# Rotation by a lane shuffle in attention, and a redistributed expert layer, in a two-layer kernel on one core

### What is the reference?

```python
x = x + attention(_ln_c(x), Wq, Wk, Wv, Wo)         # 8 heads of 32, 1024 tokens per image
t = tokens(x); t = t + experts(_ln_t(t), layer 0)
x = x + conv3x3_int8(_ln_c(x), rhs)
t = tokens(x); t = t + experts(_ln_t(t), layer 1)
# in attention
def rotate_every_two(x):
    x1 = x[..., ::2]; x2 = x[..., 1::2]
    return jnp.stack((-x2, x1), axis=-1).reshape(x.shape)
qr = q * cos + rotate_every_two(q) * sin             # the same for k
# in experts: graph attention over 1,048,576 edges gives scores and two gates per token
h = x_flat @ W_gat; a_src = (h * att_src).sum(-1); a_dst = (h * att_dst).sum(-1)
...
for ei in range(4):
    hh = gelu(x @ W1[ei] + b1[ei]); out = out + g[..., None] * (hh @ W2[ei] + b2[ei])
```

### Which lines change?

Attention computes one product per projection; VectorE multiplies it by the signed sine, waits, multiplies it by the cosine, and swaps neighbouring lanes of the sine part by a shuffle, ahead of GpSimd's sum. In the expert layer the head weights are held in the array (32 columns for four tiles side by side), the result is copied and transposed; the square root of the next block is taken ahead of the pair work; expert weights and cleared tables are sent from GpSimd's queue; 44 pairs are in front, 16 in the loop and 4 direct, which read their tokens from a buffer of their own (td), loaded in front; the tail's later bias fills come one step later.

```diff
 def rotate(what, hq, i):
-    dve.tensor_tensor(t1[:, :], bank[:, 0, :], c, ALU.mult)
-    dve.tensor_tensor(t2[:, :], bank[:, 1, :], s, ALU.mult).then_inc(s_ring[slot(what, i)], 1)
+    dve.tensor_tensor(t2[:, :], bank[:, 0, :], s, ALU.mult).then_inc(s_mid, 1)
+    dve.wait_ge(s_mid, at(8, done + 1))
+    dve.tensor_tensor(t1[:, :], bank[:, 0, :], c, ALU.mult).then_inc(s_ring[slot(what, i)], 1)
+    dve.stream_shuffle(t2[:, :], t2[:, :], SWAPPED).then_inc(s_swap, 1)
...
 def project(what, hq, i):
-    for s in range(2):
-        for k in range(KK):
-            ins = pe.matmul(ps[slot(what, i)][:, s, :], wt[:, 2 * (i // 2) + s, k, P * hq:P * hq + P],
+    for k in range(KK):
+        ins = pe.matmul(ps[slot(what, i)][:, 0, :], wt[:, i // 2, k, P * hq:P * hq + P],
...
-DIRECT = 8
-PRE_PAIRS = PAIRS - 24
+DIRECT = 4
+PRE_PAIRS = PAIRS - 20
-PRE_NODES = (0, 0, 0, 1, 1, 1, 2, 2, 2, 2, 2, 2, 2, 2, 2, 2)
-PRE_ROUND = 8
+PRE_NODES = (0, 0, 0, 2, 2, 2, 2, 2, 2, 2, 2, 2, 2, 2, 2, 2)
+PRE_ROUND = 9
-PRE_LISTS = 33
-PRE_LATE = 10
-PRE_OPEN = 5
-PRE_UNIT = 13
+PRE_LISTS = 35
+PRE_LATE = 11
+PRE_OPEN = 10
+PRE_UNIT = 14
...
-            sp.dma_start(w1[:, :, :, :], w["w1"]).then_inc(s_w, 16)
-            sp.dma_start(w2[:, :, :, :], w["w2"]).then_inc(s_w, 16)
...
+            pool.dma_start(w1[:, :, :, :], w["w1"]).then_inc(s_w, 16)
+            pool.dma_start(w2[:, :, :, :], w["w2"]).then_inc(s_w, 16)
...
 def heads(b):
-    for t in range(MTT):
-        for c in range(KK):
-            ins = pe.matmul(h_node[:, t, :], xnT[:, b % 2, c, P * t:P * t + P], wg[:, c, :],
+    for c in range(KK):
+        for t in range(MTT):
+            ins = pe.matmul(h_cols[HEADS * t:HEADS * t + HEADS, :], wg[:, c, :], xnT[:, b % 2, c, P * t:P * t + P],
...
+def heads_by_row(b):
+    pe.wait_ge(s_hTs, b + 1)
...
+    pe.transpose(ps_h[:, 0:P], hT[:, :], ident[:, :]).then_inc(s_h, 1)
...
 # ScalarE, blocks of nodes
+            deviation(0)
             for b in range(NBLK):
-                act.wait_ge(s_ve, b + 1)
-                act.activation(sd[:, :], ve[:, :], ACT.Sqrt).then_inc(s_sd, 1)
...
+                if b + 1 < NBLK:
+                    deviation(b + 1)
...
+            act.dma_start(td[:, :, :].rearrange("p k l -> p (k l)"),
+                          tT[STORED, :, :, :].rearrange("p k l -> p (k l)")).then_inc(s_td, 16)
...
 # ScalarE, after the loop over windows
-            for k in range(2):
-                act.wait_ge(s_t[k], n * (16 * BL // 2) + 16 * (BP // 2 + 1))
-                act.sem_inc(s_go, 1)
-                load_tokens(BP + BL + k)
```

More of the change, by code:

```diff
@@ L56 @@
 NPAIR = NQ // 2
+SWAPPED = [i ^ 1 for i in range(32)]
 def bank_pairs():
@@ L110, in attention_layer @@
         sin = sb("sin", [P, L])
-        wt = sb("wt", [P, 6, KK, C])
+        wt = sb("wt", [P, 4, KK, C])
         ident = sb("ident", [P, P])
@@ L153, in attention_layer @@
         s_proj, s_rot, s_vps, s_vc = (sem(k) for k in ("proj", "rot", "vps", "vc"))
+        s_mid, s_swap = sem("mid"), sem("swap")
         s_sc, s_a, s_av, s_den, s_sum, s_pow = (sem(k) for k in ("sc", "a", "av", "den", "sum", "pow"))
@@ L234, in rotated @@
                     pool.wait_ge(s_ring[slot(what, i)], drained(what, i))
+                    pool.wait_ge(s_swap, at(8, 4 + 4 * (1 - hq) + i + 1))
                     to = (qr, kr)[i // 2]
@@ L452, in centre_values @@
                     dve.wait_ge(s_wt, 16)
-                    wv = wt[:, 4, :, :].rearrange("p k (h d) -> p (k h) d", d=KD)
+                    wv = wt[:, 2, :, :].rearrange("p k (h d) -> p (k h) d", d=KD)
                     dve.tensor_reduce(vsum[:, :], wv, AX.X, ALU.add).then_inc(s_csum, 1)
@@ L545, in project @@
                     pe.wait_ge(s_ring[slot(what, i)], free(what, i))
-                    for s in range(2):
-                        for k in range(KK):
-                            ins = pe.matmul(ps[slot(what, i)][:, s, :], wt[:, 2 * (i // 2) + s, k, P * hq:P * hq + P],
-                                            xnT[:, k, HALF * (i % 2):HALF * (i % 2) + HALF], start=(k == 0), stop=(k == KK - 1))
+                    for k in range(KK):
+                        ins = pe.matmul(ps[slot(what, i)][:, 0, :], wt[:, i // 2, k, P * hq:P * hq + P],
+                                        xnT[:, k, HALF * (i % 2):HALF * (i % 2) + HALF], start=(k == 0), stop=(k == KK - 1))
                     ins.then_inc(s_proj, 1)
@@ L557, in values @@
                             ins = pe.matmul(ps[slot("v", i)][:, r // 2, C * (r % 2):C * (r % 2) + C], xnT[:, k, P * t:P * t + P],
-                                            wt[:, 4, k, :], start=(k == 0), stop=(k == KK - 1))
+                                            wt[:, 2, k, :], start=(k == 0), stop=(k == KK - 1))
                     ins.then_inc(s_vps, 1)
@@ L598, in turn @@
                                 ins = pe.matmul(ps[slot("op", i)][:, r // 2, C * (r % 2):C * (r % 2) + C],
-                                                g_t[:, k, P * t:P * t + P], wt[:, 5, k, :], start=(k == 0), stop=(k == KK - 1))
+                                                g_t[:, k, P * t:P * t + P], wt[:, 3, k, :], start=(k == 0), stop=(k == KK - 1))
                         ins.then_inc(s_op, 1)
@@ L637, in attention_constants @@
     phase = (index[:, None] * angle[None, :]).astype(np.float32).astype(np.float64)
-    sign = np.where(np.arange(KD) % 2 == 0, -1.0, 1.0)
+    sign = np.where(np.arange(KD) % 2 == 0, 1.0, -1.0)
     cos = np.tile(np.cos(phase).T, (HPQ, 1))
@@ L660 @@
 HSW = GF + GH
+HEADS = P // 4
 SUMW = GH + GF
@@ L733, in ffn_layer @@
         part = sb("part", [P, 3])
-        wg = sb("wg", [P, KK, GF + 2 * GH])
+        wg = sb("wg", [P, KK, HEADS])
         a_s = sb("a_s", [P, GF])
@@ L762, in ffn_layer @@
         tt = sb("tt", [P, 2, KK, MT])
+        td = sb("td", [P, KK, MT])
         hid = sb("hid", [P, 2, MB, MT])
@@ L809, in ffn_layer @@
             tmp = sb("tmp", [P, MTT, GF])
+            hT = sb("hT", [P, P])
             with ExitStack() as coded:
@@ L879, in ffn_layer @@
         sums = late[:, 0:2 * P]
-        h_node = ps_h[:, 0:MTT * (GF + 2 * GH)].rearrange("p (t f) -> p t f", f=GF + 2 * GH)
+        h_node = ps_h[:, 0:MTT * HEADS].rearrange("p (t f) -> p t f", f=HEADS)
+        h_cols = ps_c[:, P:2 * P]
         hist = ps_h[:, 0:2 * P]
@@ L894, in ffn_layer @@
         s_w = sem("w")
+        s_td = sem("td")
+        s_hT, s_hTs = sem("hT"), sem("hTs")
         s_ident, s_gat_in = sem("ident"), sem("gat_in")
@@ L1047, in _ @@
             pool.memset(zeros[:, :], 0).then_inc(s_mem, 1)
+            pool.dma_start(w1[:, :, :, :], w["w1"]).then_inc(s_w, 16)
+            pool.dma_start(w2[:, :, :, :], w["w2"]).then_inc(s_w, 16)
+            pool.wait_ge(s_mem, 1)
+            pool.dma_start(found[P * JT:P * JT + 1, :], none[:, :]).then_inc(s_none, 16)
             for b in range(NBLK):
@@ L1051, in _ @@
                                hs[:, MTT * b:MTT * b + MTT, :]).then_inc(s_hs, 16)
+                if b % 4 == 3:
+                    pool.dma_start(spots_v[b // 4], blanks).then_inc(s_blanks, 16)
             pool.wait_ge(s_tot, 1)
@@ L1129, in up @@
                             pe.wait_ge(s_w, 32)
-                        wait(s_t[s], m, 16 * BL // 2, 16 * (t // 2 + (2 if m is LAST else 1)))
+                        if m is LAST:
+                            pe.wait_ge(s_td, 16)
+                        else:
+                            wait(s_t[s], m, 16 * BL // 2, 16 * (t // 2 + 1))
                     if 4 * k + q >= 2:
                         wait(s_act, m, 4 * LOOPED, 4 * k + q - 1)
-                ins = pe.matmul(ps_u[q % 2][:, :], w1[:, e, c, P * q:P * q + P], tt[:, s, c, :],
+                ins = pe.matmul(ps_u[q % 2][:, :], w1[:, e, c, P * q:P * q + P], td[:, c, :] if m is LAST else tt[:, s, c, :],
                                 start=(c == 0), stop=(c == KK - 1))
@@ L1184, in heads @@
                 pe.wait_ge(s_xnT, 2 * b + 2)
+                if b == 0:
+                    pe.wait_ge(s_wx, 1)
+                for c in range(KK):
+                    for t in range(MTT):
+                        ins = pe.matmul(h_cols[HEADS * t:HEADS * t + HEADS, :], wg[:, c, :], xnT[:, b % 2, c, P * t:P * t + P],
+                                        start=(c == 0), stop=(c == KK - 1), tile_position=(0, HEADS * t), skip_group_check=True)
+                ins.then_inc(s_hT, 1)
+            def heads_by_row(b):
+                pe.wait_ge(s_hTs, b + 1)
                 if b >= 1:
                     pe.wait_ge(s_hsb, b)
-                else:
-                    pe.wait_ge(s_wx, 1)
-                for t in range(MTT):
-                    for c in range(KK):
-                        ins = pe.matmul(h_node[:, t, :], xnT[:, b % 2, c, P * t:P * t + P], wg[:, c, :],
-                                        start=(c == 0), stop=(c == KK - 1))
-                ins.then_inc(s_h, 1)
```

(32 more changed lines are left out.)

### What did one profiled run look like?

How to read it: one execution, slowest core, us unless ns; L and a number is a source line. 1 busy time by engine, 2 the same in 40 slices (tenths; PEclk the granted TensorE clock), 3 DMA queues, 4 the chain that set the end, 5 groups by cost and what they waited for, 6 DMA issues and landing times. The chain is left out here.

```text
span 3944.3 us, 49916 instructions
## 1 busy us (share of the span) xinstructions
PE 3509.7 (89%) x16818; PEld 2017.0 (51%) x16818; DVE 2891.0 (73%) x6290; ACT 1490.0 (38%) x2073; POOL 1592.0 (40%) x1156
## 2 busy tenths in 40 slices
PE   7999999999994899999978988485899999969987
PEld 2333333333332665657745655364665657745655
DVE  4676676676675888999988337785888999978427
ACT  3565565565561542222223321221542222213321
POOL 4776676676671000028874400100000028774400
PEclk9999999999996899999989999686999999989998
DMA  3010110010004510101133337225511001233337
GB/s 151 12 33 1 33 33 3 31 33 12 22 22 157 186 66 34 38 33 41 45 54 59 137 134 288 89 76 180 185 65 40 33 33 41 45 54 60 142 139 277
DMA packets 150898, 307.24 MB, mean 78 GB/s; under 512 B 24676, under 2 KB 107124, under 8 KB 145540
## 3 DMA queue, kind: packets, MB, share of 16 engines
q1 hardware_dynamic: 98436, 186.07, 13.2%
q10 hardware_dynamic: 27328, 94.51, 6.3%
q0 software_dynamic: 24896, 23.49, 4.4%
HBM read 186.18 MB, written 117.83 MB: 77 GB/s over the span
## 5 line engine op out<-in xcount | busy, mean ns | idle before, releaser
L1133 PE MATMUL l_pu<-l_tt,l_w 128*128 128x512 f32 x2048 | 1008.0, 613 | 61.9 <-ACT l_hid L1338 48.5
L1144 PE MATMUL l_pd<-l_w,l_hid 128*128 128x256 f32 x4096 | 984.8, 383 | 7.1 <-ACT l_hid L1338 7.1
L1144 PEld LDWEIGHTS l_pd<-l_w,l_hid 128*128 128x128 f32 x4096 | 779.0, 192 | 290.9 <-issue 206.8
L1338 ACT ACTIVATE l_hid<-l_pu,l_b 128x512 f32<-128x512 f32 x512 | 349.9, 687 | 1022.9 <-PE l_pu L1133 1016.1
L389 DVE TENSOR_TENSOR at_pr<-at_ps,at_decay 128x1024 f32<-128x1024 f32 x512 | 601.0, 1216 | 183.7 <-PE at_ps L507 182.7
L307 ACT ACTIVATE at_ab<-at_pr 128x1024 f32<-128x1024 f32 x512 | 537.1, 1055 | 439.3 <-DVE at_pr L389 400.5
L253 POOL TENSOR_TENSOR at_ab<-at_ab 128x1024 f32<-128x1024 f32 x256 | 601.1, 2372 | 181.3 <-ACT at_ab L307 181.3
L1133 PEld LDWEIGHTS l_pu<-l_tt,l_w 128*128 128x128 f32 x2048 | 388.3, 197 | 331.9 <-issue 310.4
L1078 POOL DMA_INDIRECT l_g<-hs_rows,l_i_src x336 | 365.9, 1089 | 102.4 <-issue 102.4
L1071 POOL DMA_INDIRECT spots<-l_ad,l_i_row x128 | 175.3, 1370 | 571.5 <-DVEq L1741 533.1
L507 PE MATMUL at_ps<-at_qr,at_kr 32*128 32x512 f32 x2048 | 348.4, 643 | 14.3 <-issue 9.4
(11 more groups left out here) (366 smaller groups left out, 4147.1 us busy)
## 6 DMA issues: line engine op xcount, KB each, us to landing
ys<-l_yst ACTq DMA_DIRECT2D x112, 512.0 KB, 2.7
l_yb<-ys SPq DMA_DIRECT2D x28, 2048.0 KB, 10.3
l_tt<-tT ACTq DMA_DIRECT2D x36, 512.0 KB, 3.5
at_xt<-in_x SPq DMA_DIRECT2D x16, 1024.0 KB, 5.2
l_xt<-x SPq DMA_DIRECT2D x32, 512.0 KB, 4.2
tT<-l_xnT ACTq DMA_DIRECT2D x32, 512.0 KB, 4.6
l_xo<-x SPq DMA_DIRECT2D x28, 512.0 KB, 5.2
x<-at_xt SPq DMA_DIRECT2D x8, 1024.0 KB, 4.3
```

The costliest lines, as they stand in the source:

```text
L1133: ins = pe.matmul(ps_u[q % 2][:, :], w1[:, e, c, P * q:P * q + P], tt[:, s, c, :], start=(c == 0), stop=(c == KK - 1))
L1144: ins = pe.matmul(ps_d[r // 2][:, C * (r % 2):C * (r % 2) + C], hid[:, k % 2, c, P * r:P * r + P], w2[:, k % GE, c, :], start=False, stop= ...
L1338: act.activation(hid[:, k % 2, q, :], ps_u[q % 2][:, :], ACT.Gelu, bias=b1[:, k % GE, q:q + 1]).then_inc(s_act, 1)
```

### How long did it take before?

| | us |
|---|---|
| profiled execution | 3946.03 |
| its span | 3944.3 |
| PE busy | 3509.7 (89%) |
| DVE busy | 2891.0 (73%) |
| ACT busy | 1490.0 (38%) |
| POOL busy | 1592.0 (40%) |
| projections of attention, L548, x512 passes | 242.4 |
| experts, first product, L1133, x2048 passes | 1008.0 |
| experts, second product, L1144, x4096 passes | 984.8 |

### What was expected?

TensorE was taken to set attention's pace (575.90 of 600 us matmul). From 3944.8 us, 90 went for attention and 66 for both expert layers (33 each), giving 3789 us, range 3730 to 3840.

### What happened to the run time?

Faster: a run takes 3.5% less time than it did.

The changed kernel takes 3806.29 us (median of 8 runs, 3803.5 to 3817.01), the kernel before 3944.51 us over 8 runs: a ratio of 0.9654, 95% interval 0.9643 to 0.9665, 138 us less. That lies inside the range, 17 us above the predicted 3789.

The account below looks back on a forecast made before the run.

Parts of the forecast that it names:

- the tail: End of each expert layer: VectorE idles 61.28 us before the first direct pair; claimed 40 us less per layer.
- the halved projection: Attention: dropping half of every projection, the product with lane-swapped weights; attention was put at 90 us less.
- a longer rotation on VectorE: Attention: each of 64 rotations gains a wait and a lane shuffle, 64 us of new vector time.
- the wait: Attention, VectorE between the rotation's two multiplications: claimed perhaps 0.3 us per rotation.
- the shuffle: Attention, VectorE: lane shuffle priced like the neighbouring multiplication of the same size, 0.68 us per rotation.
- the bound: Attention, TensorE: projections cost 242 us over 512 passes, so halving them removes at most 121 us.
- the price in the stage: Attention: about 30 us of the added VectorE time gets through, as the wait falls where projections crowd.
- The rounds: Expert layer: full, 187.24 of 189 us matmul, so their four added quarters of a pair cost about 15 us.
- the late stage: Expert layer: 18.6 us without matmul, so it takes six quarters of a pair nearly free.
- The node stage: Expert layer: three more quarters against cheaper heads, early roots and no weights ahead of x; minus 8 us.
- The pace named for the end: Tail: VectorE has 15 blocks of about 6.8 us, and transfers keep it near 9 us a block at the end.

### Why was the prediction right, and where it was off?

The forecast was 3789 us, from 90 us less in attention and 33 us less in each expert layer. Measured were 3806 us.

The main cause is the halved projection, as forecast. With the attention part alone the kernel took 3858.2 us, 86 of the 138 us. The step had three parts: at most 121 us of TensorE time, since TensorE was busy 96% of the stage; a longer rotation on VectorE; and some 30 us of that let through because TensorE then waits where projections crowd. With the wait and the shuffle left out, attention ended 120 us earlier than before instead of 87. So the bound and the price in the stage, 33 us, were both about right. The parts of that price were not: the shuffle takes 0.739 us rather than 0.68, and the wait, whose 0.3 us no row stood behind, 0.04 us. Over 64 rotations that is 50 us of added VectorE time, not 63, and two thirds of it, not half, reach the stage's end; two errors against each other, so that the price fits is in part luck. In the whole kernel leaving wait and shuffle out showed only 18 us.

Four pairs of expert work, sixteen quarters, moved from the tail to the front of each layer. The rounds were said to be full, so that their four quarters would cost about 15 us, and the late stage behind them, where TensorE had 18.6 us without matmul, was said to take six nearly free. Both were about right. The stretch from the first to the last counting product (the matmuls that count edges) holds three of the four and all six; it took 268.6 us before, 282.7 after, and 268.6 with everything but the moved pairs. Of the 14 us, 10.3 are the three quarters of the rounds, 3.45 us each. The six of the late stage, 21 us of work, cost some 4, as TensorE's wait ahead of the last counting product shrank from 18.10 to 1.92 us. The fourth quarter of the rounds and three that no term of the forecast covered lie ahead of the first counting product; that stretch grew by 4.6 us, and by 2.4 in the first layer. Between the last counting product and the gates, the factors on the experts' outputs, no quarter was added; why it was 3 and 7 us shorter there is not shown.

The node stage was put at 8 us less, three more quarters included. It became 14 us shorter in the second layer (184.7 to 171.0; 10 and 11 in two other runs of the same stage) and 7 us in the first (185.6 to 178.1). With node changes and attention together the kernel took 3833.3 us, 25 less than with attention alone. The reason shown in the chain of work is the square root: before, its table load and issue stood between two blocks and VectorE waited for it; now they do not, and VectorE's own work of 8.97 us a block sets the pace, where the period was 10.17. The three quarters cost little: without them the stage took 170.8 and 174.8 us in the two layers, with them 171.0 and 178.1. The parts of the node change were not tried one by one.

The term that was mis-sized is the tail, forecast at 40 us less per layer. It gave 28 in the second layer and 25 in the first (gates to the last direct product, 193.6 to 168.3). The mechanism was there: VectorE's idle time ahead of the first direct pair shrank from 61 to 36 us. The pace named for the end, near 9 us a block, was about right too: 11 stored blocks behind that pair took 8.5 us each, where VectorE's own work on one is 6.8. But the 40 us were not added up from these, and the transfers took more of them than was allowed for. Each stored block brings a load of 2 MB of expert outputs, one of 0.5 MB of x, and a store of 0.5 MB, in a ring of three buffers, and there are 15 instead of 14 of them. With the expert outputs' loads halved the kernel took 3785.4 us, VectorE's 13.4 us of waiting for them in the second tail were gone, and that tail was 41 us shorter than before. So loads are what kept the tail short of its 40 us; that half of them gone gives just the forecast is chance. The stores, 13.6% of the chain of work in that tail, were not tried. Over both layers the tail was put 27 us too high, attention 3 too high and the nodes 5 too low; smaller gains elsewhere bring this to the 17 us by which the sum missed.

### What carries over to other kernels?

Where TensorE is full, an extra product that only permutes the lanes of another one is worth replacing by a shuffle, even though part of the gain returns as waits on VectorE (here 33 of 120 us, with VectorE 77% busy); price those waits at the steps where the work crowds, not by average load. When work moves from a tail to an earlier stage, read the earlier stage's gaps one by one: three quarters put into the full rounds cost their whole 10.3 us, five put ahead of a gap of 18 us cost 1 us of their 17. And once compute leaves a tail, sum what its ring of buffers must still load and store behind the point where the tail starts to flow.

### What did the runs show of the hardware?

Four tiles of 32 columns side by side in TensorE took a third of the time of full-width passes. In the chain of the node stage after the change:

```profile
2668.07 0.57 PE l_pc L1202 x16
...
2670.56 1.73 PE l_pd L1157 x8
```

The first line is the head product, 16 passes of 128 columns; the second 8 passes of 256. Both stream 2048 columns, in 0.57 and 1.73 us, which fits tiles that ran their passes together. The Trainium skill, page "TensorE: Matmul & The Clock Gate", section "Why this matters for your kernels", says that products with small outputs run at the same time when each has its own group of columns, 2.38 times as fast with three tiles. The trace agrees in kind, with 3.0 for four.

A wait of VectorE for its own preceding instruction cost 0.04 us, not the 0.3 us that the forecast had put there.
